# Attention on eight cores: column-tiled matmuls visited after three score steps instead of two, six weight slots, three pairs of score banks in the last quad

## The chip, the cores and the metric

The kernel runs on the 8 NeuronCores of one Trainium2 chip. Each core has one batch entry and a quarter of its query tokens (256 of 1024), and the cores exchange nothing. The metric is device time in microseconds of the slowest core. The kernel before takes 344.62 us (median of 3 runs, 344.35 to 344.66).

## The reference, cut to what matters

```python
def _L1_xattn_ref(query, key, value, mask, Wq, bq, Wk, bk, Wv, bv, Wo, bo):   # 16 heads of depth 32
    q = _split_heads(query @ Wq + bq)          # 1024 queries per batch entry, 256 of them on a core
    k = _split_heads(key @ Wk + bk)            # 2048 keys
    v = _split_heads(value @ Wv + bv)
    logits = jnp.einsum('bhqd,bhkd->bhqk', q, k) * scale + mask * NEG
    attn = jax.nn.softmax(logits, axis=-1)
    out = jnp.einsum('bhqk,bhkd->bhqd', attn, v)
    return merge_heads(out) @ Wo + bo

x = x + _L0_xattn_ref(layernorm(x), ctx, ...)      # one head of depth 512
x = x + _L0_ffn_ref(layernorm(x), ...)             # gated low-rank experts
x = x + _L1_xattn_ref(layernorm(x), ctx, ctx, mask, ...)
x = x + _L1_ffn_ref(layernorm(x), ...)             # 512 -> 128 -> 2048 -> 128 -> 512 with gelu
```

All is float32. The change lies in the multi-head attention `_L1_xattn_ref`.

## The kernel before, in words

Three stages follow one another in one program. The first (to about 201 us of the span) does the layer norms, the first attention, the experts and the projections of keys and values. The second (about 201 to 315 us) is the multi-head attention; it alone is changed. The third is the output projection and the last feed-forward.

The 16 heads are worked on in 4 quads of 4 heads. A quad goes through two passes.

The first pass finds each query's greatest score. It has 32 tiles per quad (4 heads, 2 blocks of 128 queries, 4 blocks of 512 keys). For each, TensorE does one matmul of 512 columns (`score_tile`, L1088 in the trace) into one of three PSUM banks (`FIRST`, banks 0, 1 and 4, in turn), and VectorE reduces the bank to a maximum (`part_max`, L1222). A bank can be written again when VectorE has read it (`first_read`). After a quad's last tile VectorE turns the maxima into a shift in four small operations (`shift_of`, L1166 to L1172), TensorE transposes them in two halves (`turn_shift`, L1252), and VectorE copies the two halves into the queries' tile `q_aug` (`move_shift`, L1177). The shift is then a row of the second pass's matmuls.

The second pass has 16 steps per quad, 64 in all, numbered g = 0 to 63, one per block of 128 keys. In a step TensorE computes the transposed, shifted scores of the four heads (`second`, 4 matmuls of 256 columns, L1282) into a pair of PSUM banks; the pairs (2, 3) and (5, 6) take turns, so step g waits for the exponential of step g - 2. ScalarE takes the exponential of the pair into one of four slots `exps` (L1143). Two sums are then made from a slot, both with a quarter of the array's columns per head: `values` multiplies by the values (4 matmuls of 32 output columns, L1294), and the softmax's denominator is the product with a matrix of ones. For the latter two slots are first added, on GpSimd for the first three quads (`pair_sum`, L1119) and on VectorE in the last (L1183; two such pairs are then added to one group, L1187), and `sum_pair` or `sum_last` multiplies the result by ones (L1301). There are two `pair_sum` buffers: pair j waits until pair j - 2 has been used, in the last quad partly for `sum_last`. In the trace each of these float32 matmuls stands as two, so a step's `values` are 8 rows and a sum is 8 rows; four of them, one per head, run side by side. I call what TensorE does between two stretches of scores a visit: `visit` does the `values` and sums that are due.

The first pass of quad u + 1 runs beside the second pass of quad u. The order on each engine is written out by hand. `first_pass_order` places the tiles. TensorE's loop takes periods of two steps: a step, some tiles, a step, some tiles, the visit of the period before, some tiles. A finished quad's bank (`BOTH`) is copied by ScalarE (`move_both`, L1133), VectorE inverts the denominators in four pieces (`invert`, L1197), GpSimd scales (L1125), ScalarE adds the bias (L1151). After step 63 `last_visit` does the rest.

SyncE loads the heads' keys (`load_head`): heads 10 to 13 when step 15's scores are done, heads 14 and 15 and then the third stage's weights after step 31's.

## Time and profile before

| what | value |
|---|---|
| median of 3 runs | 344.62 us |
| the profiled execution's own time | 345.44 us |
| its span, first to last instruction, slowest core (core 6) | 343.7 us |
| spans of the 8 cores | 341.9 to 343.7 us |
| granted TensorE clock, mean | 0.998 to 1.000 |
| TensorE busy (matmul), share of the span | 328.9 us, 96% |
| VectorE, ScalarE, GpSimd busy | 222.9, 150.3, 115.8 us |
| 64 exponentials on ScalarE | 62.9 us, 1024 ns each |
| 96 reductions on VectorE | 61.2 us, 680 ns each |
| 24 pair additions on GpSimd | 57.3 us, 2386 ns each |

The page is one execution on the slowest core. Times of the timeline count from the span's first instruction. A row's duration runs from its first start to its last end; a matmul's duration contains the latency through the array, so that rows of TensorE overlap, and what is spent is read from start to start. A busy TensorE is thus not one at its peak. "idle before" names the engine whose result came last.

### The profile page before, as it was taken

What the parts mean: (1) busy time and instruction counts of PE and PEld (TensorE: products, weight loads), DVE (VectorE), ACT (ScalarE), POOL (GpSimd) and SP (SyncE); (2) the same over time, 40 slices, a digit from 0 to 9 for tenths busy, and PEclk for the clock granted to TensorE, in tenths of its full rate; (3) what the DMA queues carried; (4) which work ended last, traced back from release to release, by engine and by line L of the source; (5) the groups of instructions that cost most, each with busy time, mean ns of one, the idle gap of its engine ahead of it and who ended that gap; (6) DMA issues with size and microseconds to landing.
All of it is one profiled execution on the core that took longest, in us unless ns stands there. A gap on an engine that the chain in (4) does not pass through costs nothing.

```text
span 343.7 us, 6345 instructions; the slowest of 8 cores (341.9 to 343.7 us)
## 1 busy us (share of the span) xinstructions
PE 328.9 (96%) x2401; PEld 259.3 (75%) x2401; DVE 222.9 (65%) x383; ACT 150.3 (44%) x235; POOL 115.8 (34%) x94
## 2 busy tenths in 40 slices
PE   1999999999998999999999999999999999999896
PEld 1898989898898988677888776667667666564695
DVE  5573845588739672634558888887876984785411
ACT  1473414404836261041321144556555565982363
POOL 5030301000892252560300007557657757200400
PEclk9999999999999999999999999999999999999999
DMA  7999998595999389430725118009504970000001
GB/s 187 310 320 278 146 250 287 158 199 90 132 206 240 88 196 235 93 85 0 166 73 130 50 51 190 9 13 230 130 0 125 292 231 2 0 2 2 2 15 48
DMA packets 23214, 45.18 MB, mean 131 GB/s; under 512 B 4618, under 2 KB 7690, under 8 KB 21500
## 3 DMA queue, kind: packets, MB, share of 16 engines
q1 hardware_dynamic: 22892, 44.76, 53.2%
q8 instruction: 20, 0.33, 0.4%
q14 instruction: 10, 0.08, 0.1%
q10 hardware_dynamic: 292, 0.01, 0.1%
HBM read 34.03 MB, written 8.93 MB: 125 GB/s over the span
## 4 chain that ended last, share of the span: by engine, by line
PE 85%; DMA 6%; DVE 6%; POOL 1%; ACT 1%; issue 1%; DVEq 0%
PE ps L164 21%; PE ps L903 12%; PE ps L1088 9%; PE ps L1294 9%; PE ps L1282 8%; PE ps L863 7%; DMA stage<-in_wv0T 5%; PE ps L1301 4%; DVE part_max L1222 3%; PE ps L880 3%; PE ps L1496 2%; PE ps L1490 2%; PE ps L1460 2%; PE ps L937 2%; PE ps L835 1%; DVE inverse L1197 1%
## 5 line engine op out<-in xcount | busy, mean ns | idle before, releaser
L1143 ACT ACTIVATE exps<-ps 128x1024 f32<-128x1024 f32 x64 | 62.9, 1024 | 40.6 <-PE ps L1282 40.6
L1119 POOL TENSOR_TENSOR pair_sum<-exps,exps 128x1024 f32<-128x1024 f32 x24 | 57.3, 2386 | 66.8 <-ACT exps L1143 66.8
L1222 DVE TENSOR_REDUCE part_max<-ps 128x1 f32<-128x512 f32 x96 | 61.2, 680 | 13.7 <-PE ps L1088 13.4
L1088 PE MATMUL ps<-k_aug,q_aug 100*128 100x512 f32 x128 | 48.2, 430 | 0.8 <-DVE part_max L1222 0.7
L903 PE MATMUL ps<-w_kv,ctxT 128*128 128x512 f32 x192 | 48.5, 396 | 0.0
L164 PE MATMUL ps<-ctxT,w_kv 128*128 128x512 f32 x192 | 45.0, 392 | 0.0
L903 PEld LDWEIGHTS ps<-w_kv,ctxT 128*128 128x128 f32 x192 | 35.8, 188 | 8.5 <-issue 0.5
L1282 PEld LDWEIGHTS ps<-q_aug,k_aug 100*128 100x128 f32 x256 | 36.9, 188 | 6.8 <-ACT exps L1143 2.1
L164 PEld LDWEIGHTS ps<-ctxT,w_kv 128*128 128x128 f32 x192 | 35.6, 188 | 7.3
L1282 PE MATMUL ps<-q_aug,k_aug 100*128 100x256 f32 x256 | 40.4, 286 | 0.0
L1294 PE MATMUL ps<-exps,v_sb 128*32 128x256 f32 x512 | 34.4, 385 | 0.0
L1088 PEld LDWEIGHTS ps<-k_aug,q_aug 100*128 100x128 f32 x128 | 23.0, 188 | 14.9 <-DVE part_max L1222 10.9
L574 ACT ACTIVATE v_sb<-ps 128x512 f32<-128x512 f32 x16 | 9.6, 597 | 48.1 <-PE ps L903 48.0
L571 ACT ACTIVATE k_part<-ps,bk 128x512 fp32r<-128x512 f32 x16 | 10.9, 688 | 32.7 <-PE ps L164 27.3
L164 PEld LDWEIGHTS ps<-folded,ctxT 128*128 128x128 f32 x192 | 23.4, 189 | 0.2
L164 PE MATMUL ps<-folded,ctxT 128*128 128x258 f32 x192 | 23.5, 282 | 0.0
L723 DVE SCALAR_TENSOR_TENSOR k_part<-ps,bk,k_part 128x512 fp32r<-128x512 f32 x16 | 11.8, 740 | 17.9 <-ACT k_part L571 16.7
L771 DVE TENSOR_REDUCE early_max<-ps 128x1 f32<-128x1024 f32 x16 | 19.5, 1224 | 5.2 <-PE ps L1088 5.2
L1294 PEld LDWEIGHTS ps<-exps,v_sb 128*32 128x32 f32 x512 | 13.5, 109 | 12.4 <-issue 5.4
L937 PE MATMUL ps<-exps_high,ctx_high 128*128 128x258 f32 x64 | 18.3, 286 | 1.2 <-DVE ctx_low L744 1.2
L937 PE MATMUL ps<-exps_high,ctx_low 128*128 128x258 f32 x64 | 18.1, 282 | 0.0
L937 PE MATMUL ps<-exps_low,ctx_high 128*128 128x258 f32 x64 | 18.0, 282 | 0.0
(197 smaller groups left out, 498.3 us busy)
## 6 DMA issues: line engine op xcount, KB each, us to landing
k_aug<-scratch_k SPq DMA_DIRECT2D x48, 256.0 KB
scratch_k<-k_part SPq DMA_DIRECT2D x32, 256.0 KB, 7.8
stage<-in_ctxT SPq DMA_DIRECT2D x4, 1024.0 KB, 16.4
stage<-in_ctx SPq DMA_DIRECT2D x4, 1024.0 KB, 8.9
q_aug<-q_part SPq DMA_DIRECT2D x48, 32.0 KB, 1.9
w_q_v<-in_wq0T SPq DMA_DIRECT2D x4, 256.0 KB, 6.7
w_k<-in_wk SPq DMA_DIRECT2D x1, 1024.0 KB, 10.0
stage<-in_wk SPq DMA_DIRECT2D x1, 1024.0 KB, 13.0
```

The source lines that it names most:

```text
L164: last = nc.tensor.matmul(out, w, x, start=(k == 0), stop=(k == len(pairs) - 1))
L771: v.tensor_reduce(m.early_max[:, i // 2, i % 2:i % 2 + 1], ps[:, at:at + 2, :].rearrange("p n k -> p (n k)"), AX_X, ALU.max).then_inc(dve_ ...
L863: last = mm(out, w, x, start=(k == 0), stop=(k == len(pairs) - 1))
L903: last = mm(out, w, x, start=(j == 0), stop=(j == len(pairs) - 1))
L937: last = mm(ps[:, c, 0:NT], rows[a][:, k, cols(c)], exps[b][:, k, :], start=(n + k + i == 0), stop=(n == NCH - 1 and k == CT - 1 and i == ...
L1088: return nc.tensor.matmul(out, q_aug[u][:, h, cols(t)], k_aug[(u * HPQ + h) % HEAD_SLOTS][:, n * 512:(n + 1) * 512], start=True, stop=True)
L1119: nc.gpsimd.tensor_tensor(pair_sum[j % 2][:, :, :], probs[2 * j % P_SLOTS][:, :, :], probs[(2 * j + 1) % P_SLOTS][:, :, :], ALU.add).then_ ...
L1143: nc.scalar.activation(probs[g % P_SLOTS][:, :, :].rearrange("p (a b) q -> p a (b q)", a=2), ps[:, at:at + 2, :], ACT.Exp).then_inc(exp_do ...
L1222: v.tensor_reduce(part_max[:, h * QT + t, n:n + 1], ps[:, bank, :], AX_X, ALU.max).then_inc(first_read, 1)
L1282: last = mm(ps[:, SECOND[g % 2] + h // 2, h % 2 * OWN:(h % 2 + 1) * OWN], k_aug[(u * HPQ + h) % HEAD_SLOTS][:, cols(kt)], q_aug[u][:, h, : ...
L1294: last = mm(ps[h * HD:(h + 1) * HD, BOTH, 0:OWN], v_sb[kt // CT][:, kt % CT, (u * HPQ + h) * HD:(u * HPQ + h + 1) * HD], probs[g % P_SLOTS ...
L1301: last = mm(ps[h * HD:(h + 1) * HD, bank, at:at + OWN], ones[:, 0:HD], exps[:, h, :], start=begin, stop=end, skip_group_check=True)
```

## The change

The visit's rhythm becomes three steps. `VISITS` lists, by a quad's step, after which step a visit stands and what it does: after step 4 the values of steps 0 to 2 and the sum of pair 0, after 7 those of 3 to 5 with pairs 1 and 2, after 10 of 6 to 8 with pair 3, after 13 of 9 to 11 with pairs 4 and 5, and after 17 (step 1 of the next quad) of 12 to 15 with pairs 6 and 7. I write V4, V7, V10, V13 and V17 for them. In the last quad the visits are V4, V7, V10, V13, one after step 63 with the values of steps 12 and 13 (V15), and the rest in `last_visit`; the three `sum_last` stand in V10, V13 and V15. `exps` has six slots. Tiles of the first pass are placed per step and before or after the visit (`FIRST_QUAD`, `EACH_QUAD`), the turn of the shift stands after step 14, `move_both` before the exponential of a quad's step 2, one `invert` in each of steps 4 to 7, the bias after step 12. In the last quad the scores go round three bank pairs, (2, 3), (5, 6) and (0, 1), so that step g waits for the exponential of step g - 3. The two further slots lie where the third stage's `v1` was, and `v1` moves to where the keys of head 7 were.

```diff
-P_SLOTS = 4
+P_SLOTS = 6
-    m.exps = [at(f"exps{i}", 8 * tile + i * tile // 2, [P, HPQ, OWN]) for i in range(P_SLOTS)]
+    weights = [8 * tile, 8 * tile + tile // 2, 9 * tile, 9 * tile + tile // 2, small + 2 * tile, small + 2 * tile + tile // 2]
+    m.exps = [at(f"exps{i}", offset, [P, HPQ, OWN]) for i, offset in enumerate(weights)]
-    m.w = {"wo1": at("wo1", small, wide), "v1": at("v1", small + 2 * tile, [P, 1, FF]),
+    m.w = {"wo1": at("wo1", small, wide), "v1": at("v1", 3 * tile, [P, 1, FF]),
...
-MOVE_AT, INVERT_AT, SCALE_AT, BIAS_AT = 0, 1, 2, 3
+VISITS = {4: ((0, 3), (0,)), 7: ((3, 6), (1, 2)), 10: ((6, 9), (3,)), 13: ((9, 12), (4, 5)), 17: ((12, 16), (6, 7))}
+LAST_VALUES, LAST_SUM_AT = (12, 14), {10: 0, 13: 1, 15: 2}
+MOVE_STEP, INVERT_STEP, SCALE_AT, BIAS_STEP, TURN_STEP = 2, 4, 4, 12, 14
...
-QUAD1_SLOTS = {p: (2, 2, 1) for p in range(6)}
+FIRST_QUAD = ((2, 0), (2, 0), (2, 0), (2, 0), (2, 1), (3, 0), (2, 0), (2, 1), (3, 0), (2, 0), (2, 1), (2, 0))
+EACH_QUAD = ((1, 0), (2, 1), (2, 0), (1, 0), (2, 0), (2, 1), (2, 0), (1, 0), (2, 1), (2, 0), (1, 0), (2, 1), (2, 0), (1, 0),
+             (2, 1), (2, 0))
+FIRST_TILES_STEP = 12
...
+    LAST_RING, RING_OF_THREE = (2, 5, 0), STEPS - KT
...
+            if g > RING_OF_THREE + 2:
+                pe.wait_ge(exp_done, g - 2)
+            elif g == RING_OF_THREE + 2:
+                pe.wait_ge(first_read, sh.first_count)
+            elif g >= 2:
                 pe.wait_ge(exp_done, g - 1)
...
+        def visit(g):
+            u, (begin, end), pairs = visit_after(g)
+            for kt in range(begin, end):
+                values(u * KT + kt)
+            if u < QUADS - 1:
+                for j in pairs:
+                    sum_pair(u * QP + j)
+            elif g % KT in LAST_SUM_AT:
+                sum_last(LAST_SUM_AT[g % KT])
...
-        for p in range(PERIODS):
-            second(2 * p)
-            for x in beside[p][0]:
-                first(x)
-            second(2 * p + 1)
-            for x in beside[p][1]:
-                first(x)
-            if p > 0:
-                visit(p - 1)
-            for x in beside[p][2]:
-                first(x)
+        for g in range(STEPS):
+            second(g)
+            for x in beside[g][0]:
+                first(x)
+            visit(g)
+            for x in beside[g][1]:
+                first(x)
```

What stands in a row on TensorE at a visit in the third quad, before (L1088 a tile, L1294 values of a step, L1301 a pair's sum, L1282 scores):

```order
L1088 MATMUL ps<-k_aug_113,q_aug_127 128x512 x2
L1294 MATMUL ps<-exps_128,v_sb_120 32x256 x4
L1294 MATMUL ps<-exps_129,v_sb_120 32x256 x4
L1301 MATMUL ps<-pair_sum_132,ones 32x256 x4
L1088 MATMUL ps<-k_aug_113,q_aug_127 128x512
L1282 MATMUL ps<-q_aug_126,k_aug_118 128x256
L1282 MATMUL ps<-q_aug_126,k_aug_119 128x256
L1282 MATMUL ps<-q_aug_126,k_aug_110 128x256
L1282 MATMUL ps<-q_aug_126,k_aug_111 128x256
L1088 MATMUL ps<-k_aug_113,q_aug_127 128x512 x2
```

The same in the changed program (L1113, L1320, L1327 and L1308 are the same four):

```order
L1113 MATMUL ps<-k_aug_114,q_aug_127 128x512 x2
L1320 MATMUL ps<-exps_133,v_sb_120 32x256 x4
L1320 MATMUL ps<-exps_128,v_sb_121 32x256 x4
L1320 MATMUL ps<-exps_129,v_sb_121 32x256 x4
L1327 MATMUL ps<-pair_sum_135,ones 32x256 x4
L1327 MATMUL ps<-pair_sum_134,ones 32x256 x4
L1113 MATMUL ps<-k_aug_114,q_aug_127 128x512
L1308 MATMUL ps<-q_aug_126,k_aug_118 128x256
L1308 MATMUL ps<-q_aug_126,k_aug_119 128x256
L1308 MATMUL ps<-q_aug_126,k_aug_110 128x256
L1308 MATMUL ps<-q_aug_126,k_aug_111 128x256
```

Two steps' values and one sum stood between scores; now three steps' values and two sums stand there, with the one tile behind them.

What stands on TensorE in the last quad from the sum of the second group (`sum_last(1)`, the L1301 row) on, before:

```order
L1301 MATMUL ps<-pair_sum_133,ones 32x256 x4
L1282 MATMUL ps<-q_aug_127,k_aug_112 128x256
L1282 MATMUL ps<-q_aug_127,k_aug_113 128x256
L1282 MATMUL ps<-q_aug_127,k_aug_114 128x256
L1282 MATMUL ps<-q_aug_127,k_aug_115 128x256
L1282 MATMUL ps<-q_aug_127,k_aug_112 128x256
L1282 MATMUL ps<-q_aug_127,k_aug_113 128x256
L1282 MATMUL ps<-q_aug_127,k_aug_114 128x256
L1282 MATMUL ps<-q_aug_127,k_aug_115 128x256
L1294 MATMUL ps<-exps_130,v_sb_122 32x256 x4
L1294 MATMUL ps<-exps_131,v_sb_122 32x256 x4
L1282 MATMUL ps<-q_aug_127,k_aug_112 128x256
```

And in the changed program, from the visit with that sum (L1327) on:

```order
L1320 MATMUL ps<-exps_131,v_sb_122 32x256 x4
L1320 MATMUL ps<-exps_132,v_sb_122 32x256 x4
L1320 MATMUL ps<-exps_133,v_sb_122 32x256 x4
L1327 MATMUL ps<-pair_sum_135,ones 32x256 x4
L1308 MATMUL ps<-q_aug_127,k_aug_112 128x256
L1308 MATMUL ps<-q_aug_127,k_aug_113 128x256
L1308 MATMUL ps<-q_aug_127,k_aug_114 128x256
L1308 MATMUL ps<-q_aug_127,k_aug_115 128x256
L1308 MATMUL ps<-q_aug_127,k_aug_112 128x256
L1308 MATMUL ps<-q_aug_127,k_aug_113 128x256
L1308 MATMUL ps<-q_aug_127,k_aug_114 128x256
L1308 MATMUL ps<-q_aug_127,k_aug_115 128x256
```

Two steps and a visit stood behind that sum before step 62's scores; now step 62's scores follow at once.

VectorE in the last quad, from its first pair addition to its last, before (L1183 pair, L1187 group, L1197 inversion):

```order
L1183 TENSOR_TENSOR pair_sum_132<-exps_128,exps_129 128x1024
L1197 RECIPROCAL inverse<-bo 128x64 x4
L1183 TENSOR_TENSOR pair_sum_133<-exps_130,exps_131 128x1024
L1187 TENSOR_TENSOR pair_sum_133<-pair_sum_132,pair_sum_133 128x1024
L1183 TENSOR_TENSOR pair_sum_132<-exps_128,exps_129 128x1024
L1183 TENSOR_TENSOR pair_sum_133<-exps_130,exps_131 128x1024
L1187 TENSOR_TENSOR pair_sum_133<-pair_sum_132,pair_sum_133 128x1024
L1183 TENSOR_TENSOR pair_sum_132<-exps_128,exps_129 128x1024
L1183 TENSOR_TENSOR pair_sum_133<-exps_130,exps_131 128x1024
L1187 TENSOR_TENSOR pair_sum_133<-pair_sum_132,pair_sum_133 128x1024
L1183 TENSOR_TENSOR pair_sum_132<-exps_128,exps_129 128x1024
```

And now (L1207, L1211, L1221):

```order
L1207 TENSOR_TENSOR pair_sum_134<-exps_128,exps_129 128x1024
L1207 TENSOR_TENSOR pair_sum_135<-exps_130,exps_131 128x1024
L1211 TENSOR_TENSOR pair_sum_135<-pair_sum_134,pair_sum_135 128x1024
L1221 RECIPROCAL inverse<-bo 128x64 x2
L1207 TENSOR_TENSOR pair_sum_134<-exps_132,exps_133 128x1024
L1221 RECIPROCAL inverse<-bo 128x64 x2
L1207 TENSOR_TENSOR pair_sum_135<-exps_128,exps_129 128x1024
L1211 TENSOR_TENSOR pair_sum_135<-pair_sum_134,pair_sum_135 128x1024
L1207 TENSOR_TENSOR pair_sum_134<-exps_130,exps_131 128x1024
L1207 TENSOR_TENSOR pair_sum_135<-exps_132,exps_133 128x1024
L1211 TENSOR_TENSOR pair_sum_135<-pair_sum_134,pair_sum_135 128x1024
L1207 TENSOR_TENSOR pair_sum_134<-exps_128,exps_129 128x1024
```

The seven pair and three group additions are the same; the inversions stand two and two.

## Rows read from the trace of the kernel before

**Rows 1.** The page: its head, the busy shares of part 1, the chain of part 4.
```profile
span 343.7 us, 6345 instructions; the slowest of 8 cores (341.9 to 343.7 us)
PE 328.9 (96%) x2401; PEld 259.3 (75%) x2401; DVE 222.9 (65%) x383; ACT 150.3 (44%) x235; POOL 115.8 (34%) x94
...
PE 85%; DMA 6%; DVE 6%; POOL 1%; ACT 1%; issue 1%; DVEq 0%
```

**Rows 2.** Who waited for whom, 180 to 344 us: total, times, longest.
```profile
ACT exps L1143 <- PE ps L1282: 40.6, 36, 2.4
PEld ps L1088 <- DVE part_max L1222: 10.9, 32, 0.7
```

**Rows 3.** Timeline of PE, one period: start, us, engine, line, operation, tiles, count.
```profile
249.47 1.07 PE L1294 MATMUL ps<-exps,v_sb 128*32 128x256 f32 x16
250.36 0.61 PE L1301 MATMUL ps<-pair_sum,ones 128*32 128x256 f32 x8
250.91 0.50 PE L1088 MATMUL ps<-k_aug,q_aug 100*128 100x512 f32 x1
251.24 0.63 PE L1282 MATMUL ps<-q_aug,k_aug 100*128 100x256 f32 x4
251.72 0.62 PE L1088 MATMUL ps<-k_aug,q_aug 100*128 100x512 f32 x2
252.64 0.75 PE L1088 MATMUL ps<-k_aug,q_aug 100*128 100x512 f32 x2
253.32 1.05 PE L1294 MATMUL ps<-exps,v_sb 128*32 128x256 f32 x13
```

**Rows 4.** Timeline of PE: the first visit, then the last quad.
```profile
208.33 1.07 PE L1294 MATMUL ps<-exps,v_sb 128*32 128x256 f32 x16
...
287.37 0.74 PE L1282 MATMUL ps<-q_aug,k_aug 100*128 100x256 f32 x4
287.95 1.04 PE L1252 MATMUL ps<-ident,shift 128*98 128x128 f32 x8
...
290.27 0.61 PE L1301 MATMUL ps<-pair_sum,ones 128*32 128x256 f32 x8
290.82 1.22 PE L1282 MATMUL ps<-q_aug,k_aug 100*128 100x256 f32 x8
291.97 1.07 PE L1294 MATMUL ps<-exps,v_sb 128*32 128x256 f32 x16
...
304.93 0.61 PE L1301 MATMUL ps<-pair_sum,ones 128*32 128x256 f32 x8
...
311.96 0.61 PE L1294 MATMUL ps<-exps,v_sb 128*32 128x256 f32 x8
```

**Rows 5.** Timeline of DVE, quad 0.
```profile
202.37 7.26 DVE L1222 TENSOR_REDUCE part_max<-ps 128x1 f32<-128x512 f32 x12
210.30 3.19 DVE L1222 TENSOR_REDUCE part_max<-ps 128x1 f32<-128x512 f32 x5 [0.66 <-PE ps L1088]
...
225.25 1.47 DVE L1169 TENSOR_SCALAR shift_hi<-row_max 128x8 fp32r<-128x8 f32 x1
```

**Rows 6.** Timeline of DVE, last quad.
```profile
286.05 0.17 DVE L1169 TENSOR_SCALAR shift_hi<-row_max 128x8 fp32r<-128x8 f32 x1
...
288.58 1.31 DVE L1177 CAST q_aug<-ps 2x512 fp32r<-2x512 f32 x2 [2.08 <-PE ps L1252]
...
305.68 1.23 DVE L1183 TENSOR_TENSOR pair_sum<-exps,exps 128x1024 f32<-128x1024 f32 x1 [1.05 <-PE ps L1301]
...
308.27 1.23 DVE L1183 TENSOR_TENSOR pair_sum<-exps,exps 128x1024 f32<-128x1024 f32 x1
```

**Rows 7.** Timeline of POOL at 224 us.
```profile
224.32 2.38 POOL L1119 TENSOR_TENSOR pair_sum<-exps,exps 128x1024 f32<-128x1024 f32 x1 [1.45 <-ACT exps L1143]
```

**Rows 8.** Timeline of ACT at 252 us.
```profile
251.91 1.95 ACT L1143 ACTIVATE exps<-ps 128x1024 f32<-128x1024 f32 x2 [1.87 <-PE ps L1282]
```

**Rows 9.** Stretch, its us, busy us of each engine, clock, DMA share, GB/s.
```profile
246.00:247.00 1.00, 1.00 (x24) 0.39 (x12) 0.92 (x2) 0.56 (x2) 0.76 (x1) 1.00 0.13 33
```

83 lines of the change are left out of this document (38 added, 45 removed).

## The prediction

> **What bounds the kernel now.** I read the page first, then the waits, then TensorE's timeline in the stage that is changed, last the other engines' rows around it. TensorE is busy 96% of the span and carries 85% of the chain that ended last [rows 1]. The waits say who could hold it: ScalarE waits 40.6 us for scores, and TensorE's weight load waits 10.9 us for VectorE's read of a tile's bank [rows 2]. So TensorE sets the end, with VectorE close behind, and the whole profile turns on start-to-start times in TensorE's rows.
>
> A steady period of two steps [rows 3] goes from the visit at 249.47 to that at 253.32: 3.85 us. Its parts, start to start: 16 rows of values 0.89, so four side by side take about 0.216 (a group), the first of a visit 0.024 more; 8 rows of a sum are two groups, 0.43. From the sum's start to the tile behind it 0.55, so leaving a visit costs 0.12 over the two groups. The tile then takes 0.33 and not the 0.235 of one in a pair, another 0.10. A step's scores take 0.47. In the last quad the way in shows too: two steps from 290.82 to the visit at 291.97 take 1.15, of which 8 x 0.118 = 0.94 is work, and part of the 0.21 is the 0.10 of the first score. One visit costs in all about 0.33 beyond its work [rows 3, 4].
>
> **What the change saves.** Visits before: 31, one per two steps, the last runs into the end. After: five in each of the four quads, 20. 11 x 0.33 = 3.6 us of TensorE's time. Work is equal: 64 steps, 96 tiles, the same values and sums. If TensorE alone set the pace, 3.6 us would be the gain.
>
> **What it costs: the first three quads.** I call a visit's start V and count from it; the tile behind a visit of n groups starts at T = V + 0.216 n + 0.14.
>
> *VectorE's reads.* A read takes 0.68 and follows the last in 0.60 ((7.26 - 0.68)/11), the first after a pause starts 0.54 behind its matmul's start (209.76, which is 208.33 + 1.43, to 210.30), and the second 0.10 later than the 0.60 [rows 4, 5]. With three banks a tile can start when the third before it has been read (0.05 later), and a visit behind such a tile starts 0.43 after it: that gives 0.54 + 0.70 + 0.68 + 0.05 + 0.43 = 2.40 for the period's five tiles, and the rows show 253.32 - 250.91 = 2.41. The rule holds, so I use it.
>
> *Quad 0.* Thirteen tiles stand before V4 instead of twelve before the first visit, VectorE sets the pace, and V4 starts at 208.33 + 0.60 = 208.93. V4 to V7 and V7 to V10 hold eight tiles each. The eighth waits for the fifth's read: 0.54 + 0.70 + 3 x 0.60 + 0.68 + 0.05 = 3.78 after T, the visit at T + 4.22. TensorE's own work would be 3.49, so 0.73 is lost twice. V4 has 8 groups, V7 10: 1.87 + 4.22 = 6.09 and 2.30 + 4.22 = 6.52.
>
> *Six tiles between visits* (V10 to V13, and all of the next quads but one interval): TensorE needs 3.03 from T. The first and third step share banks: exponential starts 0.67 after its scores (251.24 to 251.91) and takes 1.03 [rows 3, 8], so the third may start 1.73 after the first, where tiles and scores fill 1.66. T + 3.10. V10 to V13: 1.87 + 3.10 = 4.97.
>
> *V13 to V17* holds eight tiles and both halves of the shift's turn, ten reads for VectorE, where TensorE has 7.06 us of work. VectorE starts it late: the shift's TENSOR_SCALAR took 1.47 us at 225.25, and 0.17 at 286.05 [rows 5, 6]; in the first case GpSimd's addition ran from 224.32 to 226.70 [rows 7], and the operation ended with it. In the new order GpSimd's pair 5 starts when step 11's exponential ends, V10 + 1.87 + 0.33 + 1.70 = 3.9, and ends at V10 + 6.35; the shift comes at about V10 + 4.6, inside it. VectorE goes on at V10 + 6.6. From there three tiles, then ten more slots of which the seventh frees the tenth: 9 x 0.60 + 2 x 0.06 + 0.68 + 0.05 + 0.43 = 6.7, so V17 at V10 + 13.3, and V13 to V17 takes 8.35 us, 1.3 over TensorE's work. If the addition did not hold the shift it would be 8.05. The rule for this is in the Trainium skill, SBUF — State Buffer, section "Who interferes with whom": a VectorE operation in a two-port mode and a GpSimd one take a shared pair of ports by turns, whole instructions long. By that rule the wait comes in quads 0 and 1, as I have it; without it the sum would be 0.6 us lower.
>
> Quad 0 up to V17: 208.93 + 6.09 + 6.52 + 4.97 + 8.35 = 234.86. The next quad: V17 to V4 with 12 groups 2.73 + 3.10 = 5.83; V4 to V7 4.97; V7 to V10 2.30 + 3.10 = 5.40; 4.97; 8.35: 29.52, V17 at 264.38. Then 5.83 + 4.97 + 5.40, and V10 to V13, with two steps without tiles, 4.5 and about 0.2 for pair 5, which GpSimd ends at V10 + 6.35 while V13's second sum wants it at 6.27. V13 at 285.3, its 10 groups 2.30, step 46 at 287.6. Before it started at 287.37 [rows 4], with the same work done. **So the first three quads bring +0.2 us**: eight visits fewer up to this point (14 instead of 22) give 2.6 us, and waits of 1.5 (eight-tile intervals), 2.6 (V13 to V17, twice), 0.6 (exponentials, eight times) and 0.2 take it back, less about 2 us that TensorE waited there before (0.1 in each five-tile period, more where inversions stood among the tiles).
>
> *What costs nothing.* The inversions (0.45 each) stand where VectorE has over 0.5 us free behind a visit. move_both stands in a gap of ScalarE. GpSimd ends pair 2 at V4 + 6.35, and V7's second sum wants it at V4 + 4.97 + 1.75 = 6.72: 0.37 to spare. Head 10's keys are asked for after step 15 and first used in step 20, about 8 us later; before, the four heads asked for at 230 had landed by 247 [rows 9], about 4 us each in order. The weights still come long before the third stage; `v1` at a new place moves nothing in time.
>
> **What it costs: the last quad.** Before, step 46 starts at 287.37 and the last group of the stage ends its issue at 311.96 + 0.43 = 312.39: 25.0 us [rows 4]. After, counted from step 46:
>
> - the turn stands at 0.58, and its copies end 1.95 after it (287.95 to 288.58 + 1.31) [rows 4, 6]. Before, a visit lay between the turn and step 48; now only step 47. Step 48 starts at 2.58, with 0.75 us idle.
> - From step 48 as zero: V17 at 1.2 (step 49 waits for exponential 47 until 0.63), 12 groups, V4 at 5.6, V7 8.6, V10 11.7, each three steps 1.5, the entry and exit, and 6 groups (1.32). sum_last(0) in V10 ends, with the array's latency, at 13.6.
> - VectorE's pair 27 needs that sum's buffer and starts 0.14 later (before: 304.93 + 0.61 to 305.68). A pair and a group take 2.59 (305.68 to 308.27), a single one 1.23 [rows 4, 6]. 27 and its group from 13.76, 28 from 16.35 to 17.6. Pair 29 needs sum_last(1), the end of V13: V13 starts at 15.95 (step 61 waits for exponential 59), ends at 17.9. Pair 29 from 18.03, its group until 20.6, pair 30 until 21.85.
> - TensorE has done steps 62, 63 and V15's values by 19.9, waits for group 3, waits again for pair 30, and ends four sums of two groups later: 21.92 + 1.73 = 23.65.
>
> 2.58 + 23.65 = 26.2: **+1.2 us**. The reason is the place of the sums: sum_last(0) moves from behind step 55 to behind step 58, sum_last(1) from behind 59 to behind 61, and the six additions (7.7 us) behind the first now outlast TensorE's eight. The third bank pair takes away the waits for exponentials in steps 50 to 58, worth some tenths, which this chain swallows.
>
> **Sum.** +0.2 + 1.2 = +1.4 us on a span of 343.7 us; the profiled execution's own time is 345.44, 1.7 above its span and 0.8 above the median of the runs, so 344.62 + 1.4 = 346.0. What ends in the third stage starts from the last division as before.
>
> Bounds of what the trace does not show: a visit of 8 to 12 groups is longer than those of 4 to 6 in the rows; a group there takes between 0.216 and the first one's 0.24, at most 0.2 us a visit, and I take 0.216. The wait of a tile for its bank in eight-tile intervals: from 0 (the tiles arrange themselves) to 0.73 twice. The turn's crowding: 0 to 1.3 twice, I take 1.3, as the gate's rule reproduced the period. GpSimd's margin of 0.37 at V7 and V13: from 0 to about 0.3 lost six times, I take 0.2 once. End chain: from 0 to 1.8, I take the chain as its rows add up.
>
> **Rivals.**
> - *B, the visits' saving arrives (faster).* VectorE's reads fit beside the longer visits. For it: VectorE is busy only 223 of 344 us, and a longer visit gives it time to empty the banks. Against: it can empty only three. TensorE's own sums are 5.36, 5.79, 4.97, 7.06 for quad 0 and 1.3 less in the next: 4.0 us off, with the end as forecast 346.0 - 4.0 = 342.0. Decides: V13 to V17 under 7.4 us. Chance 0.2.
> - *C, the end hides (no change).* The last additions lie beside TensorE's sums and the last quad takes what TensorE needs, 2.58 + 22.4 = 25.0, as before; only +0.2 stays, 344.8. For it: VectorE has idle time in the last quad. Against: the buffers, which no idle time frees. Chance 0.2.
> - *D, GpSimd is late (slower still).* Its pairs 2 and 5 are wanted 0.37 us after they end at best; with 0.3 lost in six visits, 347.8. Speaks against it: GpSimd's 2.38 varies little. Chance 0.1.
> - *A, the forecast*, 0.5.
>
> **How the numbers follow.** A is 346.0 with its own 345.3 to 347.2. B's and D's values are ends that hold part of their chance; the range 342.4 to 347.8 leaves about half of B and of D out. A measurement of this kernel tells 0.2% (0.7 us) from no change. Faster: B and the low tail of C, 0.24. Within 0.2%: most of C and A's low edge, 0.22. Slower: 0.54.
>
> **What would show it.** Between visits of a middle quad: 5.8, 5.0, 5.4, 5.0, 8.3 us; V4 to V10 in quad 0 over 12 us. The shift's TENSOR_SCALAR over 1 us long in quads 0 and 1. Step 46 within 0.7 us of 287.6. In the last quad, TensorE idle before step 48 and again, about 0.7 and 1.2 us, before the third group's sum and pair 30's sum, with VectorE's additions named as releaser. The forecast is wrong if step 46 starts before 286, or if nothing is idle before the last sums.

## The result and the profile after

The changed kernel takes 346.45 us (median of 4 runs, 346.12 to 346.62) where the kernel before takes 344.6 in the same comparison (4 runs, 344.35 to 344.66): ratio 1.005, 95% interval 1.0038 to 1.0063. It is slower by 1.8 us. Forecast were 346.0 us, slower, with a range of 342.4 to 347.8.

The page of the changed kernel, on core 2, its slowest (the profiled execution's own time is 346.62 us): the span, the busy times and the chain that ended last.

```profile
span 344.9 us, 6343 instructions; the slowest of 8 cores (343.1 to 344.9 us)
PE 328.7 (95%) x2401; PEld 259.6 (75%) x2401; DVE 225.3 (65%) x383; ACT 149.7 (43%) x235; POOL 114.8 (33%) x94
...
PE 84%; DVE 10%; ACT 1%; DMA 1%; issue 1%; POOL 1%; SPq 0%; DVEq 0%; ACTq 0%
```

Against [rows 1] TensorE is as busy as before, 328.7 against 328.9 us, though eleven visits are gone. This row cannot show what the change does: an entry or an exit is a gap between starts that the rows' durations cover. What moved is the chain, where VectorE has 10% and had 6% (and the DMA 1% and had 6%).

Its waits from 180 to 344 us, as in [rows 2] (who waits for whom, total us, times, longest):

```profile
ACT exps L1170 <- PE ps L1308: 35.8, 30, 2.9
DVE part_max L1246 <- PE ps L1113: 12.6, 11, 2.0
POOL pair_sum L1144 <- PE ps L1327: 8.8, 8, 1.8
PEld ps L1113 <- DVE part_max L1246: 6.6, 19, 0.4
PEld ps L1308 <- ACT exps L1170: 3.4, 11, 0.4
```

The wait for VectorE's reads, which I had expected to grow, is smaller (6.6 against 10.9 us). Score steps wait more often for exponentials (3.4 us in 11 waits; before, the row of L1282 had 2.1 us in 5), and GpSimd now waits for the sums. A table of waits lists only what the profile could see as one, and the short waits that decide here are better read from start-to-start times.

All eight cores agree in these lengths within 0.1 us. From the first score step (step 0) to step 46 the kernel before takes 84.7 us and the changed one 85.7; from step 46 to the start of the last row of values 24.84 and 25.55; from there to the end 31.5 in both. That is +1.05, +0.7 and nothing: 1.8 us, the whole loss. In the profiled execution of one run below, e4, the second die ran slower at a lower granted clock, and its lengths are those of cores 0 to 3.

An interval of six tiles in the second quad, TensorE, core 2 (start, us, engine, line, operation, tiles, count; L1113 is a tile, L1308 a step's scores, L1320 values, L1327 a sum):

```profile
237.37 0.63 PE L1308 MATMUL ps<-q_aug,k_aug 100*128 100x256 f32 x4
...
238.29 0.63 PE L1308 MATMUL ps<-q_aug,k_aug 100*128 100x256 f32 x4
238.76 0.40 PE L1113 MATMUL ps<-k_aug,q_aug 100*128 100x512 f32 x1
239.12 0.75 PE L1308 MATMUL ps<-q_aug,k_aug 100*128 100x256 f32 x4
239.70 0.63 PE L1113 MATMUL ps<-k_aug,q_aug 100*128 100x512 f32 x2
240.26 1.50 PE L1320 MATMUL ps<-exps,v_sb 128*32 128x256 f32 x24
```

The step at 238.29 keeps TensorE for 0.47 us, the one at 239.12 for 0.58, and it starts 0.36 behind its tile where one that does not wait starts 0.24 behind (e8 below). It stands 1.75 us behind the first step (237.37), whose exponential it has to wait for. Nothing stands in brackets behind it, since the rows overlap.

The end of the last quad, TensorE and then VectorE (L1207 a pair's addition, L1211 a group's):

```profile
302.15 1.50 PE L1320 MATMUL ps<-exps,v_sb 128*32 128x256 f32 x24
303.47 0.61 PE L1327 MATMUL ps<-pair_sum,ones 128*32 128x256 f32 x8
304.02 1.69 PE L1308 MATMUL ps<-q_aug,k_aug 100*128 100x256 f32 x12
305.63 1.50 PE L1320 MATMUL ps<-exps,v_sb 128*32 128x256 f32 x24
306.95 0.61 PE L1327 MATMUL ps<-pair_sum,ones 128*32 128x256 f32 x8
307.50 1.21 PE L1308 MATMUL ps<-q_aug,k_aug 100*128 100x256 f32 x8
308.64 1.07 PE L1320 MATMUL ps<-exps,v_sb 128*32 128x256 f32 x16
310.49 0.64 PE L1327 MATMUL ps<-pair_sum,ones 128*32 128x256 f32 x8 [0.78 <-DVE pair_sum L1211]
310.95 0.61 PE L1320 MATMUL ps<-exps,v_sb 128*32 128x256 f32 x8
311.82 0.64 PE L1327 MATMUL ps<-pair_sum,ones 128*32 128x256 f32 x8 [0.26 <-DVE pair_sum L1207]
...
304.22 1.23 DVE L1207 TENSOR_TENSOR pair_sum<-exps,exps 128x1024 f32<-128x1024 f32 x1 [1.73 <-ACT exps L1170]
305.48 1.23 DVE L1211 TENSOR_TENSOR pair_sum<-pair_sum,pair_sum 128x1024 f32<-128x1024 f32 x1
306.81 2.36 DVE L1207 TENSOR_TENSOR pair_sum<-exps,exps 128x1024 f32<-128x1024 f32 x2
309.21 1.23 DVE L1211 TENSOR_TENSOR pair_sum<-pair_sum,pair_sum 128x1024 f32<-128x1024 f32 x1
310.54 1.23 DVE L1207 TENSOR_TENSOR pair_sum<-exps,exps 128x1024 f32<-128x1024 f32 x1
```

VectorE starts when the sum at 303.47 has used the buffer, makes six additions with hardly a pause, and TensorE waits twice for them.

### The profile page after: what moved, and what is told of

The parts are those of the page before. It is cut to its first block, busy times and chain, and to the rows that moved or that the text cites. A ratio compares the mean times of both kernels' runs of the same rounds, so it can differ in the third digit from the quotient of the medians.

```text
span 344.9 us, 6343 instructions; the slowest of 8 cores (343.1 to 344.9 us)
## 1 busy us (share of the span) xinstructions
PE 328.7 (95%) x2401; PEld 259.6 (75%) x2401; DVE 225.3 (65%) x383; ACT 149.7 (43%) x235; POOL 114.8 (33%) x94
## 4 chain that ended last, share of the span: by engine, by line
PE 84%; DVE 10%; ACT 1%; DMA 1%; issue 1%; POOL 1%; SPq 0%; DVEq 0%; ACTq 0%
PE ps L164 21%; PE ps L904 12%; PE ps L1113 9%; PE ps L864 7%; PE ps L1320 7%; PE ps L1308 7%; PE ps L938 5%; DVE part_max L1246 4%; PE ps L1327 3%; PE ps L881 3%; PE ps L1520 2%; PE ps L1514 2%; PE ps L1484 2%; DVE pair_sum L1207 1%; PE ps L836 1%; DMA xs<-in_x 1%
## 5 line engine op out<-in xcount | busy, mean ns | idle before, releaser
L1246 DVE TENSOR_REDUCE part_max<-ps 128x1 f32<-128x512 f32 x96 | 60.3, 682 | 12.9 <-PE ps L1113 12.6
L1113 PE MATMUL ps<-k_aug,q_aug 100*128 100x512 f32 x128 | 47.8, 424 | 0.8 <-DVE q_aug L1201 0.5
L1308 PEld LDWEIGHTS ps<-q_aug,k_aug 100*128 100x128 f32 x256 | 36.5, 188 | 7.9 <-ACT exps L1170 3.4
L1308 PE MATMUL ps<-q_aug,k_aug 100*128 100x256 f32 x256 | 41.1, 289 | 0.7 <-DVE q_aug L1201 0.5
L1113 PEld LDWEIGHTS ps<-k_aug,q_aug 100*128 100x128 f32 x128 | 22.7, 188 | 13.4 <-DVE part_max L1246 6.6
L1320 PE MATMUL ps<-exps,v_sb 128*32 128x256 f32 x512 | 32.1, 383 | 0.0
L572 ACT ACTIVATE k_part<-ps,bk 128x512 fp32r<-128x512 f32 x16 | 10.9, 687 | 31.5 <-PE ps L164 26.9
L1320 PEld LDWEIGHTS ps<-exps,v_sb 128*32 128x32 f32 x512 | 14.6, 109 | 12.7 <-ACT exps L1170 2.2
```

Of the source, the lines that this page charges most:

```text
L1113: return nc.tensor.matmul(out, q_aug[u][:, h, cols(t)], k_aug[(u * HPQ + h) % HEAD_SLOTS][:, n * 512:(n + 1) * 512], start=True, stop=True)
L1246: v.tensor_reduce(part_max[:, h * QT + t, n:n + 1], ps[:, bank, :], AX_X, ALU.max).then_inc(first_read, 1)
L1308: last = mm(ps[:, second_bank(g) + h // 2, h % 2 * OWN:(h % 2 + 1) * OWN], k_aug[(u * HPQ + h) % HEAD_SLOTS][:, cols(kt)], q_aug[u][:, h, ...
L1320: last = mm(ps[h * HD:(h + 1) * HD, BOTH, 0:OWN], v_sb[kt // CT][:, kt % CT, (u * HPQ + h) * HD:(u * HPQ + h + 1) * HD], probs[g % P_SLOTS ...
```

## The experiments

The runs of this section but the last were on two chips that both granted TensorE 0.91 of its clock over the span; the changed kernel's rows by stretch (the last section has them) show the lower clock in the first stage alone, and its lengths in the attention stage are those of the first chip. So totals are compared as ratios to the kernel before on the same chip (361.7 to 361.9 us), and stages by their lengths, core by core.

| kernel | ratio (95% interval) | step 0 to 46 | step 46 to last values |
|---|---|---|---|
| before | 1 | 84.7 | 24.84 |
| changed, again | 1.0051 (1.0035 to 1.0067) | 85.7 | 25.55 |
| e1: two-step visits in quads 0 to 2 | 0.9986 (0.9977 to 0.9995) | 83.7 | 25.16 |
| e2: four buffers for pair sums | 1.0008 (0.9998 to 1.0017) | 85.7 | 24.08 |
| e3: e1 and e2 | 0.9946 (0.9934 to 0.9958) | 83.7 | 23.70 |
| e4: GpSimd's pair 5 short | 1.0032 (1.0021 to 1.0043) | 85.1 | 25.52 |
| e5: a tile out of the turn's stretch | 1.0042 (1.0028 to 1.0055) | 85.3 | 25.53 |
| e6: short reads | 0.9943 (0.9928 to 0.9957) | 81.7 | 25.53 |
| e10: e1 with short reads | 0.9909 (0.9895 to 0.9923) | 81.1 | 25.18 |
| e12: a tile ahead of the third step | 1.0029 (1.0018 to 1.0041) | 85.1 | 25.52 |
| e8: short reads, short exponentials | 0.9857 (0.9840 to 0.9875) | 79.1 | 25.37 |
| e13: mixed rhythm | 0.9964 (0.9949 to 0.9978) | 84.2 | 24.06 |
| e14: before with inversions apart | 0.9969 (0.9956 to 0.9981) | 83.7 | 24.82 |

**The changed kernel again**, unaltered.

> The changed kernel unaltered, so that its ratio and its stage lengths are had on the same chip as the variants sent with it. Expected: 1.005 times the kernel before; 85.7 us from the first score step (step 0) to step 46 and 25.55 us from step 46 to the start of the last row of values, as in its first profile.

It gave 1.0051 and the same two lengths as its first profile. What follows is thus not the chip.

**e1: the old rhythm in the first three quads, the new last quad.**

```diff
+TWO = {2 * j + 3: ((2 * j, 2 * j + 2), (j,)) for j in range(QP)}
...
-    if step + KT in VISITS and u > 0:
+    if step == 1 and u > 0:
...
-    return (u, *VISITS.get(step, ((0, 0), ())))
+    return (u, *(VISITS if u == QUADS - 1 else TWO).get(step, ((0, 0), ())))
```

with the tiles placed for it (`FIRST_QUAD` two, then two and one behind the visit; `EACH_QUAD` fewer at steps 12 to 18).

> The changed kernel with the old two-step rhythm (visits and tile places) in quads 0 to 2; only the last quad keeps three steps per visit and three bank pairs. My theory (the first three quads' longer intervals wait for VectorE and for exponentials and give the visits' saving back; the last quad loses 0.7): first visit to step 46 as before, 79.0 us; step 46 to the end of the last sum about 25.3, since the visit between the turn and step 48 is back. Time 344.9, range 344.6 to 345.3. Rival (the visits of the first three quads do save time, and all of the loss lies in the last quad): slower than the changed kernel's 346.45 by 1 us or more.

Measured: 83.7 us to step 46, 2.0 less than with the long rhythm, for the same work with eight visits more. So the long rhythm costs 2.0 us net. It was also 1.0 us less than the kernel before, which has the same rhythm; I had expected the two to be equal here, and the ratio to come out just above 1. Starts of successive visits, taken from TensorE's rows, show where: over quads 1 and 2 the kernel before has 4.35 us in the period with the four inversions, twice, and e1 has 3.86 there; all other periods agree within 0.02. The last quad was 25.16, 0.3 over the kernel before.

**e2: four pair-sum buffers in the last quad.** Two more buffers at the place of a head's keys no longer used; VectorE's pair j waits for the use of pair j - 4.

```diff
...
-            dve.wait_ge(*pair_used(j - 2))
+            if j < POOL_PAIRS + 2:
+                dve.wait_ge(*pair_used(j - 2))
+            elif j >= POOL_PAIRS + 4:
+                dve.wait_ge(*pair_used(j - 4))
...
```

> The changed kernel with four pair_sum buffers in the last quad, so that pair 27 waits for no sum_last. Theory (the chain of six additions behind sum_last(0) is held by the buffers): TensorE's two waits before the last sums, 0.78 and 0.26 us, go, time 346.45 - 1.0 = 345.4. Rival (VectorE's work or the exponentials hold the additions, not the buffers): the waits stay, 346.4.

The last quad fell by 1.47 us, to 24.08, where I had given the two waits, 1.0. TensorE's rows of it and, behind them, VectorE's pair 27 (core 0; the lines are 8 further on):

```profile
321.31 1.50 PE L1328 MATMUL ps<-exps,v_sb 128*32 128x256 f32 x24
322.63 0.61 PE L1335 MATMUL ps<-pair_sum,ones 128*32 128x256 f32 x8
323.18 1.21 PE L1316 MATMUL ps<-q_aug,k_aug 100*128 100x256 f32 x8
324.31 1.07 PE L1328 MATMUL ps<-exps,v_sb 128*32 128x256 f32 x16
325.20 0.61 PE L1335 MATMUL ps<-pair_sum,ones 128*32 128x256 f32 x8
325.63 0.61 PE L1328 MATMUL ps<-exps,v_sb 128*32 128x256 f32 x8
326.07 0.61 PE L1335 MATMUL ps<-pair_sum,ones 128*32 128x256 f32 x8
...
318.11 1.16 DVE L1215 TENSOR_TENSOR pair_sum<-exps,exps 128x1024 f32<-128x1024 f32 x1
```

From the values of V15 to the sum behind them there is 0.89 us here, and 1.85 in the changed kernel (308.64 to 310.49); from the next values to the last pair's sum 0.44 against 0.87 (310.95 to 311.82). Both waits for VectorE are gone, because its pair 27 starts (318.11) before the sum of the visit at step 10 (319.15 on TensorE) instead of behind it. The end chain of the prediction is real, and it is the buffers that make it.

**e3: both.**

> Both: old rhythm in quads 0 to 2, three steps per visit and four pair_sum buffers in the last. Theory: the two gains add, 344.9 - 1.0 = 343.9, under the kernel before by 0.7. Rival (they are one and the same wait): 344.9.

107.4 us from step 0 to the last values, against 109.5 before and 111.3 in the changed kernel: ratio 0.9946. This is the fastest kernel of the study that computes everything, 0.5% below the kernel before. The two gains add; it is 2.1 us under the kernel before and not the 0.7 that I gave, 1.0 by the first three quads (which e1 had shown) and 1.1 by the last. Its last quad (23.70) is 0.38 shorter than that of e2, as e1's is 0.39 shorter than that of the changed kernel, and both have a visit between the turn and step 48, which fills the 0.75 us that TensorE idles there in the changed kernel and costs some 0.33 itself. (That this is the reason is argued, not tried.)

**e4: the addition that holds VectorE, cut.** GpSimd's pair 5 of each quad adds 8 of its 256 columns per head; the denominators lack the rest.

```diff
-                nc.gpsimd.tensor_tensor(pair_sum[j % 2][:, :, :], probs[2 * j % P_SLOTS][:, :, :],
-                                        probs[(2 * j + 1) % P_SLOTS][:, :, :], ALU.add).then_inc(pair_added, 1)
+                n = 8 if j % QP == 5 else OWN
+                nc.gpsimd.tensor_tensor(pair_sum[j % 2][:, :, 0:n], probs[2 * j % P_SLOTS][:, :, 0:n],
+                                        probs[(2 * j + 1) % P_SLOTS][:, :, 0:n], ALU.add).then_inc(pair_added, 1)
```

> The changed kernel, but GpSimd's addition of pair 5 in quads 0 to 2 takes only 8 of 256 columns per head (so the denominators lack the rest). Theory (the addition holds the shift's TENSOR_SCALAR, and this moves V17 only as far as the chain of VectorE's reads goes on without it): TENSOR_SCALAR 0.17 us in all quads, V13 to V17 from 8.30 to about 8.05 us twice, time 346.45 - 0.6 = 345.9. Rival 1 (TensorE sets V13 to V17): no change, 346.4. Rival 2 (the held shift is all of the wait there, 1.6 us each): 343.6.

VectorE and GpSimd at the shift, first in the changed kernel (core 2):

```profile
225.55 1.75 DVE L1193 TENSOR_SCALAR shift_hi<-row_max 128x8 fp32r<-128x8 f32 x1
...
224.88 2.39 POOL L1144 TENSOR_TENSOR pair_sum<-exps,exps 128x1024 f32<-128x1024 f32 x1 [2.43 <-ACT exps L1170]
```

and then in e4 (core 0):

```profile
242.15 0.17 DVE L1194 TENSOR_SCALAR shift_hi<-row_max 128x8 fp32r<-128x8 f32 x1
...
241.49 0.26 POOL L1145 TENSOR_TENSOR pair_sum<-exps,exps 128x32 f32<-128x32 f32 x1 [2.40 <-ACT exps L1171]
```

An operation of 8 columns lasts 1.75 us while a 2.39 us addition runs on GpSimd, ends with it (227.30 and 227.27), and lasts 0.17 when the addition is gone. The long stretch V13 to V17 falls from 8.30 to 8.05, step 0 to 46 by 0.6, both as forecast.

**e5: one tile out of the long stretch**, into the one behind it.

```diff
-EACH_QUAD = ((1, 0), (2, 1), (2, 0), (1, 0), (2, 0), (2, 1), (2, 0), (1, 0), ...
+EACH_QUAD = ((1, 0), (2, 1), (1, 0), (1, 0), (2, 0), (2, 1), (3, 0), (1, 0), ...
```

> The changed kernel with one tile of the next quad's scores moved: in each later quad the third step of the table gives one tile instead of two and the seventh gives three instead of two, so one tile leaves the stretch between the visits of steps 13 and 17 (8.30 us) for the stretch behind it (5.95 us). My theory: VectorE's reads set the long stretch (it holds eight tiles at 0.68 us each, the 1.75 us operation and the moves of the shift) and the tensor engine the stretch behind it. Then the long one falls by 0.6 to 0.7 us, by a reduction instead of by a matmul of 0.235 us, and the other grows by 0.3 to 0.6 us; total 0 to 0.3 us per quad less, ratio to the kernel before 1.003 to 1.005. Rival: the tensor engine's own work sets both, then -0.24 and +0.24, and the time does not change.

V13 to V17 fell from 8.30 to 7.71 us, by 0.59: a read of VectorE (0.60) and not a matmul (0.235). V17 to V4 grew from 5.96 to 6.33. So VectorE sets the first; the second gained 0.37, more than the tile's own work. Per quad -0.22, in all -0.4 us. The rival is ruled out for the long stretch.

**e6 and e10: VectorE's reads short**, in the long rhythm and in the two-step rhythm. Each reduction reads 64 of 512 columns, and the maxima lack the rest.

```diff
-            v.tensor_reduce(part_max[:, h * QT + t, n:n + 1], ps[:, bank, :], AX_X, ALU.max).then_inc(first_read, 1)
+            v.tensor_reduce(part_max[:, h * QT + t, n:n + 1], ps[:, bank, 0:64], AX_X, ALU.max).then_inc(first_read, 1)
```

> The changed kernel with each row-maximum reduction reading 64 of its 512 columns, so VectorE frees a bank some 0.5 us earlier (the maxima lack the rest). My theory: the changed rhythm was given 8 visits less before step 46, but lost their gain to VectorE's reads in the long stretches and to the steps that wait for an exponential. With short reads only the second loss stays: step 0 to step 46 from 85.7 to about 81.8 us, and step 46 to the last row of values from 25.55 to about 24.2; 1.005 falls to about 0.990 of the kernel before. Rival: the tensor engine is full in both rhythms and the visits save nothing; then short reads take under 1 us here, too.

> The kernel with two-step visits in the first three quads and the changed last quad (e1), with the same short reads of 64 columns. It is the partner of e6: both differ in the rhythm of the first three quads alone. My theory: with VectorE out of the way the fewer visits of e6 show, less what its steps wait for exponentials: 22 visits before step 46 here against 14 there, 8 x 0.33 = 2.6 us, against some 1.8 us of waits; so step 0 to step 46 is 82.0 to 82.6 us here, equal to e6 or up to 0.8 us longer (with full reads it was 83.7, 2.0 us SHORTER than the changed kernel). Rival: what the long rhythm loses has nothing to do with VectorE; then this kernel stays 2.0 us ahead of e6.

To step 46 the long rhythm gained 4.0 us (81.7; my 81.8) and the two-step one 2.6 (81.1; I had 82.0 to 82.6). I had them equal or the long one ahead; it is still 0.6 us behind, though it has eight visits less. Intervals between visits say why, here for the second quad, V17 to V4, V4 to V7, V7 to V10, V10 to V13, V13 to V17:

| kernel | intervals, us | sum |
|---|---|---|
| changed | 5.96, 5.09, 5.53, 5.09, 8.30 | 29.97 |
| e5 | 6.33, 5.09, 5.53, 5.09, 7.70 | 29.74 |
| e12 (below) | 5.84, 4.99, 5.43, 4.98, 8.44 | 29.68 |
| e6 | 5.96, 5.09, 5.53, 5.09, 7.72 | 29.39 |
| e8 (below) | 5.72, 4.86, 5.31, 4.86, 7.52 | 28.28 |
| e1, eight two-step intervals | 3.84 to 3.86 (four), 3.04, 4.14, 3.26, 3.49 | 29.36 |
| e10, the same | 3.74 (four), 3.04, 4.15, 3.26, 3.49 | 28.90 |

The four six-tile intervals did not move at all with short reads: as they stand, VectorE does not set them. It sets the first quad (V4 1.4 us sooner in e6, the two eight-tile intervals 0.75 each) and 0.6 us of the long stretch. Short reads do not free the shift: in e6 it is its COPY that lasts 2.37 us beside GpSimd's addition. But the turn starts 1.76 us behind the end of the shift there, so this is not what is left of the stretch. The end of the kernel also stayed as it was (25.53 us; I had 24.2): no tile is left in the last quad. That part of my expectation was an oversight.

**e8: e6 with short exponentials too**, over 256 of 512 columns of a bank from the seventh step on; the weights lack the rest.

```diff
-            nc.scalar.activation(probs[g % P_SLOTS][:, :, :].rearrange("p (a b) q -> p a (b q)", a=2),
-                                 ps[:, at:at + 2, :], ACT.Exp).then_inc(exp_done, 1)
+            n = 512 if g < P_SLOTS else 256
+            nc.scalar.activation(probs[g % P_SLOTS][:, :, :].rearrange("p (a b) q -> p a (b q)", a=2)[:, :, 0:n],
+                                 ps[:, at:at + 2, 0:n], ACT.Exp).then_inc(exp_done, 1)
```

> The changed kernel with reductions over 64 of 512 columns, as in e6, and from the seventh step on exponentials over 256 of each bank's 512 columns (the maxima and the weights lack the rest), so that neither VectorE nor ScalarE holds a bank for long. What is left of the step 0 to step 46 is the tensor engine's own work in the long rhythm. My theory: 8 visits fewer than in e10 (two-step rhythm, short reads, 81.1 us, where no step waited for an exponential) are worth 8 x 0.33 us, and e6 (81.7 us) had lost that to exponentials, 0.13 to 0.2 us in each of its eight six-tile intervals, and to the turn of the shift (7.72 us in V13 to V17 against 7.06 of work, twice). Only the first goes here: 80.1 to 80.7 us, 0.4 to 1.0 under e10. Rival: fewer and longer visits save less than 0.33 us each; then this run stays at e10's 81.1 or above although nothing waits.

Step 0 to 46 took 79.1 us, 2.6 under e6 and 2.1 under e10, where I had given 0.4 to 1.0. Each six-tile interval lost 0.22 to 0.24 us. TensorE's rows of one, behind two rows from the turn of the quad before (core 0):

```profile
244.17 1.09 PE L1113 MATMUL ps<-k_aug,q_aug 100*128 100x512 f32 x2
245.10 0.64 PE L1309 MATMUL ps<-q_aug,k_aug 100*128 100x256 f32 x4
...
261.95 0.63 PE L1309 MATMUL ps<-q_aug,k_aug 100*128 100x256 f32 x4
262.42 0.40 PE L1113 MATMUL ps<-k_aug,q_aug 100*128 100x512 f32 x1
262.66 0.63 PE L1309 MATMUL ps<-q_aug,k_aug 100*128 100x256 f32 x4
263.12 0.63 PE L1113 MATMUL ps<-k_aug,q_aug 100*128 100x512 f32 x2
```

From the tile to the third step 0.24 us, where the changed kernel had 0.36, and from that step to the next tile 0.46 instead of 0.58. The wait costs twice: 0.12 until it ends, and 0.12 because the step that waited takes that much longer. Without waits the visits show: this quad is 0.6 us shorter than e10's with three visits fewer, while its long stretch (7.52) still stands 0.46 over the 7.06 us of TensorE's work that the prediction worked out. The two upper rows show the excess: the pair of tiles behind the turn takes 0.93 us and not 0.46, beside the 1.31 us in which VectorE copies the shift out of two of the tiles' banks. e10 has one tile in this place, and it takes no longer than others (0.32). Without this wait the three visits would be worth 1.08 us, 0.36 each, beside the 0.33 of the prediction; all eight up to step 46, counted the same way, 0.37 each.

**e12: a tile moved ahead of the third step**, in each six-tile interval.

```diff
-             ... (2, 0), (1, 0), (2, 1), (2, 0), (1, 0), (2, 1), ...
+             ... (2, 0), (2, 0), (1, 1), (2, 0), (2, 0), (1, 1), ...
```

> The changed kernel with one tile moved across one score step in each interval of six tiles: from behind the third score step (in front of the visit) to in front of it, so that two tiles, not one, stand between the second and the third step. Number of tiles per interval, visits and everything else unchanged. My theory: the third step waits for the first one's exponential, and a score matmul that has waited costs some 0.1 us more than one that has not; with one tile more ahead of it (0.235 us) nothing waits. Each of the eight such intervals before step 46 falls by 0.13 to 0.2 us: step 0 to step 46 from 85.7 to 84.1 to 84.7 us, ratio to the kernel before from 1.005 to 1.001 to 1.002. Rival: what these intervals (5.10 us) lose is the visits' own length, or VectorE's reads of the tile that now comes sooner; then they stay within 0.05 us.

Half of it came. Each interval fell by 0.10 to 0.11 us (5.09 to 4.98) where I gave 0.13 to 0.2, and the long stretch grew by 0.12; to step 46 it is 85.1 (I had 84.1 to 84.7), ratio 1.0029 (1.001 to 1.002). The rows (core 0) show where the other half is:

```profile
258.31 0.63 PE L1308 MATMUL ps<-q_aug,k_aug 100*128 100x256 f32 x4
258.79 0.62 PE L1113 MATMUL ps<-k_aug,q_aug 100*128 100x512 f32 x2
259.25 0.63 PE L1308 MATMUL ps<-q_aug,k_aug 100*128 100x256 f32 x4
259.71 0.75 PE L1113 MATMUL ps<-k_aug,q_aug 100*128 100x512 f32 x2
260.30 0.64 PE L1308 MATMUL ps<-q_aug,k_aug 100*128 100x256 f32 x4
260.78 0.40 PE L1113 MATMUL ps<-k_aug,q_aug 100*128 100x512 f32 x1
```

The third step no longer waits (0.48 to the next tile), but the second tile of the pair ahead of it now does: the pair takes 0.59 us where the pair before takes 0.46. It is a tile's wait for its bank, so for VectorE, whose read of that bank ends at 259.91; the tile starts at 259.96. One wait was traded for a shorter one.

**e13: a mixture.** Two-step visits in quad 0, three-step ones with the moves of e12 and e5 in quads 1 and 2, e2's four buffers, and four tiles more at the end of quad 0.

```diff
-EACH_QUAD = ((1, 0), (2, 1), (2, 0), (1, 0), (2, 0), (2, 1), (2, 0), ...
+SECOND_QUAD = ((1, 0), (1, 1), (1, 0), (2, 1), (2, 0), (2, 1), (2, 0), ...
+EACH_QUAD = ((2, 0), (1, 1), (1, 0), (1, 0), (2, 0), (2, 1), (3, 0), ...
-    return (u, *VISITS.get(step, ((0, 0), ())))
+    return (u, *(TWO if u == 0 else VISITS).get(step, ((0, 0), ())))
```

> A kernel put together from what the runs showed: two-step visits in the first quad, where VectorE's reads set the pace; three-step visits in the second and third, with a tile more ahead of the third step (e12) and one tile moved out of the stretch of the turn (e5); the last quad with three bank pairs and four buffers for the pair sums (e2). My theory: e3 (two steps in all of the first three quads, 83.7 us from step 0 to step 46) less 0.4 us in each of the two quads with the long rhythm, as 29.97 - 4 x 0.2 - 0.25 = 28.9 us stand against 29.37: 82.9 us to step 46, then 23.7 to the last row of values; ratio 0.992 of the kernel before against e3's 0.9946. Rival: the turn's stretch eats the gain in a kernel that comes into it with more tiles; then it equals e3 or is up to 0.5 us slower.

It missed, and its rival held: 84.2 us to step 46, 0.5 over e3, where I had it 0.8 under. In quad 0 the stretch up to the visit at step 17 is the two-step kernel's but for the four tiles, which are 0.94 us of matmuls and cost 1.34 (32.58 against 31.24 us from step 0); the one beside the turn cost 0.51 alone (4.67 against 4.16). Mixing the rhythms did not bring the visits' saving either. What the later stretches lost I have not taken apart.

**e14: the kernel before with its four inversions apart.**

```diff
-MOVE_AT, INVERT_AT, SCALE_AT, BIAS_AT = 0, 1, 2, 3
+MOVE_AT, INVERT_AT, SCALE_AT, BIAS_AT = 0, 2, 4, 6
...
-            inverts = list(range(CHUNKS)) if p % QP == INVERT_AT and p >= QP else []
...
+                if i < 2 and p >= QP and p % QP in (INVERT_AT, INVERT_AT + 1):
+                    invert(p // QP - 1, 2 * (p % QP - INVERT_AT) + i)
```

> The kernel before with one part of the change alone: the four inversions of a finished quad's denominators stand one behind each of four groups of tiles (a step apart, in the third and fourth period of the next quad) instead of each behind one tile of the second period; GpSimd's scaling and the bias follow two and three periods later. Visits, tiles, slots and banks as before. My theory: e1, which has the two-step rhythm too, ran from step 0 to step 46 in 83.7 us against 84.7 before because of this alone: the one period that held all four inversions took 4.35 us in both later quads, against 3.85 of the others. Then both become 3.85, step 46 comes 1.0 us sooner, the last quad (24.85 us) stays within 0.2 us, and the ratio is 0.997. Rival: e1's other differences (where the tiles stand, when the slots come free with six of them) made the 1.0 us; then this kernel is within 0.3 us of the kernel before.

343.62 us against 344.91 on the same chip (clock 0.998 to 1.000): ratio 0.9969, and 83.7 us to step 46. The periods of 4.35 us are 3.86 and 3.85. This part of the change alone is worth 1.0 us, all of what e1 gained on the kernel before up to step 46. VectorE in the kernel before, at the period (core 6), shows why:

```profile
237.20 0.54 DVE L1197 RECIPROCAL inverse<-bo 128x64 f32<-128x64 f32 x1
237.66 0.63 DVE L1222 TENSOR_REDUCE part_max<-ps 128x1 f32<-128x512 f32 x1
238.21 0.54 DVE L1197 RECIPROCAL inverse<-bo 128x64 f32<-128x64 f32 x1
```

Each inversion holds up the next read by 0.45 us, four times in a row, and a period has less idle time on VectorE than that.

## Why the prediction was right or wrong

The sum was +1.4 us and +1.8 was measured; the direction and the two places of the loss were right, two terms had the wrong size, and one reason in the last quad was wrong. The first three quads came out 0.8 us too low in the sum and the last quad 0.5 too high; that the total is only 0.4 off is in part luck.

- *VectorE's gate in quad 0.* V4 to V7 and V7 to V10: forecast 6.09 and 6.52, measured 6.08 and 6.51. V4 moved by 0.6 us against the first visit before, as forecast. e6 shows VectorE as the cause: with short reads these intervals fall by 0.75 each.
- *The turn's stretch.* 8.35 forecast, 8.30 measured, twice. The shift's TENSOR_SCALAR was long, 1.75 us, and 8.05 without the GpSimd addition was both forecast (without its sum shown) and measured (e4). So the rule of the Trainium skill, SBUF — State Buffer, section "Who interferes with whom", that a VectorE operation in a two-port mode waits out a GpSimd one, agrees with this trace: 0.17 us beside nothing and 1.75 beside the addition, in the same operation. It was long in the third quad too (1.74 us), where I had not counted it; no tile was behind it there.
- *Six tiles between visits: the term that was too small.* I gave the wait for the exponential 0.07 us (5.83, 4.97, 5.40, 4.97); measured 5.96, 5.10, 5.54, 5.09. The start of the third step was right, 1.75 us behind the first against my 1.73. What I left out is that the matmul that has waited costs 0.12 more than one that follows another; I had the 0.10 for a visit's exit and for tiles in my own reading of [rows 3] and did not add it here. e8 measures the whole wait at 0.22 to 0.24. Eight such intervals, 0.13 short each, make 1.0 us; the long stretches (0.05 each) and the last one before V13 (0.08) were overestimated. Together that is the 0.8 by which the first three quads missed (+1.05 against +0.2).
- *What the visits save.* 0.33 us each was about right (0.36 to 0.37 from e8 and e10). The saving was there, 8 x 0.33 = 2.6 us to step 46, and was lost again: of the 2.0 us that the long rhythm costs net (changed kernel against e1), VectorE's reads make 1.4 (4.0 in the long rhythm against 2.6 in the short), and the rest, 0.6, is what e6 still lacks on e10. There the waits outweigh the visits' saving: for exponentials, by what e8 takes away, 1.8 us in the eight six-tile intervals, 0.4 in the two long stretches and 0.4 in the interval before the third quad's V13; and behind the turn twice 0.46.
- *The two microseconds waited before.* I set about 2 us for waits that go, in one line. Of these, 1.0 is the inversions' (e1, e14), a gain that would have come with any rhythm. The change hid a useful edit under a harmful one.
- *The last quad: the term that was too large.* +1.2 forecast, +0.7 measured. The wait before step 48 is as worked out (2.58 us from step 46), and so are the six additions behind the sum in V10. The step that failed is the one on step 61: I had it wait for exponential 59, but with three bank pairs it waits for 58. So V13 started 15.23 us behind step 48 and not 15.95, its sum did not hold pair 29, and VectorE's additions ran back to back to 311.77, 21.4 from step 48 where I had 21.85. The sums waited 0.96 and 0.43 us; the times of the working give 0.7 and 0.4 (the forecast's list of signs has 0.7 and 1.2). That the buffers cause it stands: e2 takes both waits away.
- *GpSimd's margin.* I took 0.2 us once. It was 0.06: from the third quad's V13 to step 46 there are 2.36 us, and 2.30 with pair 5 short (e4), while the interval before that V13 stayed 4.62.
- *Rivals.* B needed V13 to V17 under 7.4 us; it is not even so with short reads (7.72). C, the end hides, fell: the last quad took 0.7 more. Its price was wrong too: the 22.4 us that it gave TensorE from step 48 on are 21.7 in e2, where the sums wait for nothing, and that last quad is 0.75 us under the kernel before and not equal to it. D was not there (0.06 us).

Not settled: why a waiting matmul costs 0.12 more, why the last quad is shorter in e3 than in e2, and what the later stretches of e13 lost. What the six exponential slots and the third bank pair are worth by themselves was not tried.

## What to carry over

Fewer switches between matmul shapes save what they save only where no other engine owns a bank longer: draw up, for the new rhythm, each bank's writer and reader one cycle ahead, and price a wait that just appears as measured here, at 0.24 us, and not at the few hundredths by which it is late. When a change bundles several edits, run them one by one: here the inversions apart (ratio 0.9969) were worth having, and so was the new last quad once it had four sum buffers (1.1 us of e3's 2.1), while the long visits of the first three quads lost 2.0 us. A buffer pair that is released by a step that the change moves later is part of the change.
